# A four-layer graph network on one core: each 1 MB block of the matrix loaded in two halves, with a wait for each half

## The chip, the core and the metric

The kernel runs on one core of a Trainium2 chip. The metric is the device time of one execution in microseconds (us), from start to end. The engines are named as the profile names them: TensorE (PE, its weight loads PEld), VectorE (DVE), ScalarE (ACT), GpSimd (POOL) and SyncE (SP), whose sequencer issues the DMAs that load the matrix.

## What is computed

Four layers pass over the same 5120x5120 float32 matrix `adj`; the node features `x` are 5120x64. Cut to what matters:

```python
e  = concat(par_u[0]*par_u[1]*(diag_u*x_u @ W_u) + x_u, ...)   # users, items alike
h  = adj @ (adj.T @ e)                                         # sweeps 0 and 1
x  = layernorm(x + (layernorm(h)*gamma + beta + x))
w  = adj * adj
for W, b in three layers: y = (w @ y) @ W.T + b                # sweeps 2, 3 and 4
x  = layernorm(x + y)
x  = layernorm(x + 1 - 0.1*x - 0.01*sum(x * (adj @ x)))        # sweep 5
x  = layernorm(x + concat(x, (adj @ x) / (rowsum(adj)+1)) @ W3.T)   # sweep 6
```

So there are seven products of the matrix (or its transpose, or its elementwise square) with a 5120x64 operand, called sweeps. The matrix holds 105 MB and doesn't fit on the chip, so its blocks come from HBM again and again.

## The kernel before

The matrix is cut into 10 x 10 blocks of 512 x 512 float32, 1 MB each. On the host each block is laid out as [128 partitions, 4 tiles, 512], so that a partition's part of a block is one run of 8 KB. On the chip a block sits in one of 18 buffers ("slots"), `slot_sb[q]`, shape [128, 4, 512].

`plan()` writes out 631 steps. A step is the work of TensorE on one block: four matmuls, one for each of the block's four tiles (the profile records two matmuls and two weight loads for each, so a step shows as x8). There are four kinds. THIS adds the block's product to the accumulator of the sweep at hand. NEXT uses the same block, still on the chip, for the sweep that follows. BOTH does the two in one step of twice the columns of weights. TURN transposes half a block of sweep 1 that was loaded early, in sweep 0. A block with its products for two sweeps is thus loaded once; in all 460 blocks are loaded: 85 of `A_natural` and 15 early ones of `A_transposed` in sweep 0, 85 in sweep 1, 55 in each of sweeps 2 to 6. Load numbers below count from 0 in the order of issue.

Row k of a sweep is the set of blocks that make one chunk of 512 results. In sweep 1, row k (from k = 2 on) has ten blocks and ten THIS steps, and k NEXT steps besides, which run two blocks behind and, for the last ones, into the next row.

In sweeps 2, 3 and 4 the matrix is squared: ScalarE squares a block in its slot (L396), and TensorE waits for ScalarE and not for the load. At the end of a row VectorE copies the accumulator (L649, L651), TensorE projects or transposes it (L512, L515), and VectorE with GpSimd computes the norm (L556 to L566), whose result the next sweep needs.

The order on every engine is the order of the code. SP goes through the loads in the order of `bufs`: it waits until the steps that used the slot's former block are done (L356) and, for blocks of sweep 0, until VectorE has summed their rows (L358), and then issues one DMA of 1 MB (L363), whose landing raises `slot_loaded[slot]` by 16. TensorE waits for that semaphore ahead of the first matmul of a step (L462), and so does VectorE ahead of the row sums (L637) and ScalarE ahead of a square (L388).

Of the kernel before, what the change touches and what calls it, by code (L numbers as in the profile page):

```python
# [9 lines left out]
TC = C // P  # L10
# [3 lines left out]
SLOTS = 18  # L14
# [3 lines left out]
THIS, NEXT, BOTH, TURN = 0, 1, 2, 3  # L18
# [161 lines left out]
def layers_kernel(nc, out, Anat, At, x, weights, vecs, diag, par, eye):  # L180
# [5 lines left out]
    steps, bufs, turns, ends = plan()  # L186
# [22 lines left out]
    def needs(st):  # L209

        if st["part"] == TURN:
            return -1
        s = st["sweep"] - (st["part"] == THIS)
        return result_of(s, st["J"]) if s >= 0 else -1
# [10 lines left out]
    next_end = {q[1]: n for (n, part), q in ends.items() if part == NEXT}  # L225

    next_number = {n: m for m, (_, n) in enumerate(sorted(next_end.items()))}

    save_after = {max(k, ends[n, THIS][1]): n for k, n in next_end.items()}
# [7 lines left out]
    def halves(s):  # L237


        t, x = OPERAND[s], OPERAND[s + 1]  # L240
        low, high = slice(0, D), slice(D, P)
        assert abs(t - x) == 1
        return (t, low, high) if t < x else (x, high, low)

    ctx = ExitStack()
    with ctx:
        def sb(name, shape):
            return ctx.enter_context(nc.sbuf_tensor(name, shape, f32))
# [4 lines left out]
        def sem(name):  # L253
            return ctx.enter_context(nc.semaphore(name))

        slot_sb = [sb(f"slot{q}", [P, TC, C]) for q in range(SLOTS)]
# [31 lines left out]
        tr = [ps(f"transposed{q}", [P, C]) for q in range(2)]  # L288
        xT_banks = [acc_next[0], acc_next[1], tr[0], tr[1]]

        slot_loaded = [sem(f"slot{q}_loaded") for q in range(SLOTS)]
        inputs_loaded = sem("inputs_loaded")
        x_loaded = sem("x_loaded")
        x_transposed = sem("x_transposed")
# [45 lines left out]
        @block.sync  # L340
        def _(sp):

            for part, rows in x_parts:
                sp.dma_start(part, x[:, rows, :]).then_inc(x_loaded, 16)
            sp.dma_start(eye_sb[:], eye).then_inc(inputs_loaded, 16)
            sp.dma_start(w_sb[0:D], weights).then_inc(inputs_loaded, 16)
            sp.dma_start(w_sb[D:P], weights).then_inc(inputs_loaded, 16)
            sp.dma_start(v_sb[:], vecs).then_inc(inputs_loaded, 16)
            sp.dma_start(dg_sb[:], diag).then_inc(inputs_loaded, 16)
            sp.dma_start(par_sb[:], par).then_inc(inputs_loaded, 16)  # L350
            for k, b in enumerate(bufs):
                if b["kind"] != "load":
                    continue
                if b["before"] is not None:

                    sp.wait_ge(steps_done, bufs[b["before"]]["last"] + 1)  # L356
                    if b["before"] in rowsum_of_buf:
                        sp.wait_ge(rowsums_done, rowsum_of_buf[b["before"]] + 1)  # L358
                elif b["slot"] in X_SLOTS:

                    sp.wait_ge(e_ready, NT // 8)
                source = Anat if b["s"] == 0 else At
                sp.dma_start(slot_sb[b["slot"]][:], source[b["I"], b["J"]]).then_inc(slot_loaded[b["slot"]], 16)  # L363

        @block.scalar
        def _(act):

            for g in range(NT // 8):
                for h in range(2):
                    act.wait_ge(x_transposed, 2 * g + h + 1)  # L370
                    nc.scalar.copy(xT_sb[:, (2 * g + h) * C:(2 * g + h + 1) * C], xT_banks[(2 * g + h) % 4][0:D, :]).then_inc(xT_copied, 1)

            for t in range(len(turns)):
                if t >= 2:

                    act.wait_ge(steps_done, turned_use[t - 2] + 1)
                for r in range(TC):

                    if r % 2 == 0:
                        act.wait_ge(turn_row_done, t * TC // 2 + r // 2 + 1)  # L380
                    else:
                        act.wait_ge(steps_done, turns[t]["steps"][r // 2] + 1)
                    tile = turns[t]["I"] * TC + r
                    nc.scalar.activation(turned_sb[t % 2][:, r, :], tr[r % 2][:], ACT.Copy,  # L384
                                         accum_out=rowsum[:, turns[t]["J"], tile:tile + 1]).then_inc(turn_row_copied, 1)

            for src, dst, before in squares:
                act.wait_ge(slot_loaded[bufs[src]["slot"]], 16 * bufs[src]["loads"])  # L388
                source = slot_sb[bufs[src]["slot"]]
                if before is not None:  # L390

                    act.wait_ge(steps_done, before + 1)
                if dst != src:

                    act.wait_ge(steps_done, bufs[bufs[dst]["before"]]["last"] + 1)
                nc.scalar.activation(slot_sb[bufs[dst]["slot"]][:], source[:], ACT.Square).then_inc(squares_done, 1)  # L396

            for c in range(NC):
                act.wait_ge(x3_transposed, c + 1)
                if c >= 1:  # L400

                    act.wait_ge(self_projected, c)
                nc.scalar.copy(x3T, tr[0][0:D, :]).then_inc(x3T_copied, 1)  # L403

            for c, i in enumerate(ORDER[SWEEPS - 1]):

                act.wait_ge(x_ready, (SWEEPS - 1) * NC + c + 1)
                act.dma_start(out[:, i * TC:(i + 1) * TC, :], feat[OPERAND[SWEEPS]][:, i * TC:(i + 1) * TC, :]).then_inc(out_stored, 16)

            act.wait_ge(out_stored, 16 * NC)  # L410
# [11 lines left out]
        def _(pe):  # L422
# [23 lines left out]
            for k, st in enumerate(steps):  # L446
                s, n, part = st["sweep"], st["n"], st["part"]
                first = [p for p in (THIS, NEXT) if ends.get((n, p), (None,))[0] == k]

                if needs(st) + 1 > known:  # L450
                    known = needs(st) + 1
                    pe.wait_ge(x_ready, known)
                if st["source"] == "turned":
                    pe.wait_ge(turn_row_copied, (st["turn"] + 1) * TC)
                    a = turned_sb[st["turn"] % 2]
                else:
                    b = bufs[st["buf"]]
                    a = slot_sb[b["slot"]]
                    if st["squared"]:
                        pe.wait_ge(squares_done, square_of[st["buf"]] + 1)  # L460
                    else:
                        pe.wait_ge(slot_loaded[b["slot"]], 16 * b["loads"])  # L462
                if part == TURN:
                    for r in (2 * st["half"], 2 * st["half"] + 1):
                        row = st["turn"] * TC + r
# [15 lines left out]
                if part == BOTH:  # L481
                    low, _, _ = halves(s)
                    bank = acc_next[next_number[n] % 2]
                    for q in range(TC):
                        last = nc.tensor.matmul(bank[:], feats[:, st["J"] * TC + q, low:low + 2, :].rearrange("p b d -> p (b d)"), a[:, q, :],  # L485
                                                start=NEXT in first and q == 0, stop=q == TC - 1 and next_end.get(k) == n)
                elif part in (THIS, NEXT):
                    bank = acc[n % 2] if part == THIS else acc_next[next_number[n] % 2]
                    x_op = feat[OPERAND[s + part]]
                    ends_here = (this_end if part == THIS else next_end).get(k) == n  # L490

                    if part == THIS and n in both_chunk:
                        ends_here = True
                    for q in range(TC):
                        half = slice(D * (q % 2), D * (q % 2) + D)
                        last = nc.tensor.matmul(bank[half, :], x_op[:, st["J"] * TC + q, :], a[:, q, :],  # L496
                                                start=part in first and q < 2, stop=ends_here and q >= 2)
# [44 lines left out]
        def _(dve):  # L542
# [89 lines left out]
            for k, st in enumerate(steps):  # L632
                s, n = st["sweep"], st["n"]
                if k in rowsum_number:

                    b = bufs[st["buf"]]
                    dve.wait_ge(slot_loaded[b["slot"]], 16 * b["loads"])  # L637
                    V.tensor_reduce(rowsum[:, st["I"], st["J"] * TC:(st["J"] + 1) * TC], slot_sb[b["slot"]][:], AX.X, ALU.add).then_inc(rowsums_done, 1)  # L638
                if this_end.get(k) == n:

# [86 lines left out]
```

## Time and profile before

| what | us |
|---|---|
| median of 3 runs | 1354.27 (1354.02 to 1354.70) |
| the profiled execution, its own time | 1353.17 |
| its span in the profile | 1351.0 |
| TensorE matmul busy | 1318.6 (98%) |
| VectorE busy | 494.4 (37%) |
| ScalarE busy | 445.3 (33%) |
| matrix loads: packets' time as a share of the 16 DMA engines' span | 92.0% |

The span runs from the first to the last instruction of the program; 2.2 us of the profiled execution's time lie outside. The profile also splits the span in 40 slices of 33.8 us and gives for each the busy tenths of each engine, TensorE's granted clock, and what the DMA engines moved in GB/s.

### The profile page before, as it was taken

Reading aid. Unit: us, or ns where it says so; the run is one execution under the profiler, and the core shown is the slowest. Engines: PE = TensorE matmul, PEld = TensorE weight load, DVE = VectorE, ACT = ScalarE, POOL = GpSimd, SP = SyncE. Lnnn points to the kernel's source line nnn. Section 1 sums busy time; section 2 is a strip of 40 time slices with the busy share of each in tenths; the row PEclk is TensorE's granted clock in tenths of the full one; section 3 lists DMA queues with packets and bytes.
Section 4 is the critical chain, followed back from the end, with each engine's and each line's share of the span. In section 5 each row is a group of like instructions: output and inputs, shape, how many; then the busy total and the mean of one; then the engine's idle time right before and its main releaser. Section 6 shows DMA issues by size and latency. Waiting matters only on the chain.

```text
span 1351.0 us, 14586 instructions
## 1 busy us (share of the span) xinstructions
PE 1318.6 (98%) x6128; PEld 516.5 (38%) x6128; DVE 494.4 (37%) x726; ACT 445.3 (33%) x351; POOL 50.6 (4%) x55
## 2 busy tenths in 40 slices
PE   7999999999999999999999999999999899999997
PEld 5333434333333333444334443333333344443332
DVE  3999877753223232100111100322112533221433
ACT  2110112111344489655466653055671000000000
POOL 0000000011000000000000000000000000000001
PEclk8999999999999999999999999999999999999999
DMA  9999999999999999999799994999659998879996
GB/s 382 421 422 420 421 421 421 422 421 421 421 421 422 421 412 409 340 318 313 255 381 350 315 321 163 364 412 326 242 175 415 403 323 309 293 242 353 420 420 274
DMA packets 72608, 486.40 MB, mean 360 GB/s; under 512 B 13024, under 2 KB 13408, under 8 KB 13536
## 3 DMA queue, kind: packets, MB, share of 16 engines
q1 hardware_dynamic: 67264, 484.17, 92.0%
q10 hardware_dynamic: 5280, 1.31, 0.4%
q8 instruction: 49, 0.80, 0.2%
q14 instruction: 15, 0.12, 0.0%
HBM read 484.14 MB, written 1.31 MB: 359 GB/s over the span
## 4 chain that ended last, share of the span: by engine, by line
PE 89%; DMA 6%; DVE 2%; issue 1%; POOL 1%; SPq 0%; POOLq 0%; DVEq 0%
PE acc L496 40%; PE acc_next L485 25%; PE acc_next L496 17%; DMA slot<-in_A_transposed 4%; DMA slot<-in_A_natural 2%; PE transposed L470 2%; PE nat L512 1%; PE nat L515 1%; POOL row_rstd L419 1%; PE transposed L537 0%; PE nat L439 0%; PE acc_next L431 0%; PE transposed L526 0%; DMA par_sb<-in_par 0%; PE acc L439 0%
## 5 line engine op out<-in xcount | busy, mean ns | idle before, releaser
L496 PE MATMUL acc<-slot,features 128*64 128x512 f32 x2784 | 636.7, 596 | 7.8 <-DMA slot<-in_A_transposed 4.5
L396 ACT ACTIVATE slot<-slot 128x2048 f32<-128x2048 f32 x210 | 394.8, 1906 | 366.1 <-PE acc L496 151.4
L485 PE MATMUL acc_next<-slot,features 128*128 128x512 f32 x792 | 345.5, 595 | 0.0
L496 PEld LDWEIGHTS acc<-slot,features 128*64 128x64 f32 x2784 | 191.5, 137 | 381.0 <-issue 355.3
L496 PE MATMUL acc_next<-slot,features 128*64 128x512 f32 x1112 | 259.8, 593 | 0.0
L485 PEld LDWEIGHTS acc_next<-slot,features 128*128 128x128 f32 x792 | 148.7, 190 | 187.5 <-issue 184.1
L638 DVE TENSOR_REDUCE rowsums_then_x3T<-slot 128x4 f32<-128x2048 f32 x85 | 189.9, 2281 | 15.1 <-DMA slot<-in_A_natural 14.3
L649 DVE TENSOR_TENSOR acc_sb<-acc,partial 128x512 f32<-128x512 f32 x47 | 32.5, 692 | 443.9 <-issue 201.2
L496 PEld LDWEIGHTS acc_next<-slot,features 128*64 128x64 f32 x1112 | 78.2, 137 | 154.4 <-issue 150.8
L384 ACT ACTIVATE partial<-transposed 128x512 f32<-128x512 f32 x60 | 35.2, 593 | 203.7 <-PE transposed L470 203.7
L419 POOL TENSOR_TENSOR row_rstd<-row_square_sum,minus_half 128x4 f32<-128x4 f32 x50 | 50.3, 1007 | 1297.0 <-DVE row_square_sum L561 1297.0
L651 DVE COPY acc_sb<-acc 128x512 f32<-128x512 f32 x23 | 15.9, 691 | 223.5 <-PE acc L496 180.6
L403 ACT COPY rowsums_then_x3T<-transposed 64x512 f32<-64x512 f32 x10 | 5.8, 578 | 233.0 <-PE transposed L537 197.6
L512 PEld LDWEIGHTS nat<-weights_sb,acc_sb 128*64 128x64 f32 x640 | 25.0, 138 | 29.1 <-DVE acc_sb L649 12.4
L470 PEld LDWEIGHTS transposed<-eye_sb,slot 128*128 128x128 f32 x240 | 26.8, 144 | 17.8 <-issue 17.8
L566 DVE SCALAR_TENSOR_TENSOR features<-work,row_rstd 128x256 f32<-128x256 f32 x40 | 17.0, 426 | 44.8 <-POOL row_rstd L419 44.8
L470 PE MATMUL transposed<-eye_sb,slot 128*128 128x128 f32 x240 | 32.9, 281 | 0.0
L512 PE MATMUL nat<-weights_sb,acc_sb 128*64 128x64 f32 x640 | 25.6, 222 | 4.9 <-DVE acc_sb L649 4.9
L496 PE MATMUL acc<-partial,features 128*64 128x512 f32 x120 | 28.3, 592 | 0.0
L669 DVE COPY partial<-acc_next 128x512 f32<-128x512 f32 x29 | 20.0, 691 | 20.2 <-PE acc_next L496 19.6
L515 PE MATMUL nat<-eye_sb,acc_sb 128*128 128x128 f32 x120 | 19.7, 286 | 4.4 <-DVE acc_sb L649 4.4
L515 PEld LDWEIGHTS nat<-eye_sb,acc_sb 128*128 128x128 f32 x120 | 12.6, 140 | 28.9 <-issue 16.2
(62 smaller groups left out, 310.2 us busy)
## 6 DMA issues: line engine op xcount, KB each, us to landing
slot<-in_A_transposed SPq DMA_DIRECT2D x375, 1024.0 KB, 9.0
slot<-in_A_natural SPq DMA_DIRECT2D x85, 1024.0 KB, 26.6
out<-features ACTq DMA_DIRECT2D x10, 128.0 KB, 15.3
slot<-in_x SPq DMA_DIRECT2D x1, 1024.0 KB, 4.9
slot<-in_x SPq DMA_DIRECT2D x1, 256.0 KB, 5.3
weights_sb<-in_weights SPq DMA_DIRECT2D x2, 112.0 KB, 4.8
vectors_sb<-in_vecs SPq DMA_DIRECT2D x1, 160.0 KB, 4.4
eye_sb<-in_eye SPq DMA_DIRECT2D x1, 64.0 KB, 5.0
```

Source lines behind the costliest of these rows:

```text
L384: nc.scalar.activation(turned_sb[t % 2][:, r, :], tr[r % 2][:], ACT.Copy, accum_out=rowsum[:, turns[t]["J"], tile:tile + 1]).then_inc(turn ...
L396: nc.scalar.activation(slot_sb[bufs[dst]["slot"]][:], source[:], ACT.Square).then_inc(squares_done, 1)
L419: nc.gpsimd.tensor_tensor(r4[:], v4[:], minus_half[:], ALU.pow).then_inc(rstd_ready, 1)
L470: last = nc.tensor.transpose(tr[r % 2][:, q * P:(q + 1) * P], a[:, q, r * P:(r + 1) * P], eye_sb[:])
L485: last = nc.tensor.matmul(bank[:], feats[:, st["J"] * TC + q, low:low + 2, :].rearrange("p b d -> p (b d)"), a[:, q, :], start=NEXT in fir ...
L496: last = nc.tensor.matmul(bank[half, :], x_op[:, st["J"] * TC + q, :], a[:, q, :], start=part in first and q < 2, stop=ends_here and q >= 2)
L512: last = nc.tensor.matmul(nat[m % 2][half, 0, q, :], rows_q[:, half], w_sb[:, PROJECT[ms], :], start=True, stop=True)
L515: last = nc.tensor.transpose(nat_halves[m % 2][:, q, :], rows_q, eye_sb[:])
L566: return V.scalar_tensor_tensor(dst, h1[:], float(D) ** 0.5, bcast4(r4[:]), ALU.mult, ALU.mult)
L638: V.tensor_reduce(rowsum[:, st["I"], st["J"] * TC:(st["J"] + 1) * TC], slot_sb[b["slot"]][:], AX.X, ALU.add).then_inc(rowsums_done, 1)
L649: ins = V.tensor_tensor(copy[:], acc[n % 2][:], partial[:, row_chunk(n), :], ALU.add)
L669: ins = V.tensor_copy(partial[:, i, :], acc_next[m % 2][:])
```

## The change

Each block is loaded with two DMAs in place of one: tiles 0 and 1 of all 128 partitions, then tiles 2 and 3. A DMA now moves 512 KB, and a partition's part of it is a run of 4 KB. Each half has a semaphore of its own for each slot. SP issues both right after each other, with no wait between. TensorE waits for half 0 ahead of the first matmul of a step, and for half 1 ahead of the third (`q == TC // 2`). Steps on squared blocks wait for ScalarE as before. TURN steps, the squares and the row sums need the whole block and wait for both halves. Nothing else moves.

```diff
-        slot_loaded = [sem(f"slot{q}_loaded") for q in range(SLOTS)]
+        slot_loaded = [[sem(f"slot{q}_half{h}_loaded") for q in range(SLOTS)] for h in range(2)]
...
-                sp.dma_start(slot_sb[b["slot"]][:], source[b["I"], b["J"]]).then_inc(slot_loaded[b["slot"]], 16)
+                for h in range(2):
+                    tiles = slice(h * TC // 2, (h + 1) * TC // 2)
+                    sp.dma_start(slot_sb[b["slot"]][:, tiles, :], source[b["I"], b["J"]][:, tiles, :]).then_inc(slot_loaded[h][b["slot"]], 16)
...
-                act.wait_ge(slot_loaded[bufs[src]["slot"]], 16 * bufs[src]["loads"])
+                for h in range(2):
+                    act.wait_ge(slot_loaded[h][bufs[src]["slot"]], 16 * bufs[src]["loads"])
...
+                second_half = None
...
-                        pe.wait_ge(slot_loaded[b["slot"]], 16 * b["loads"])
+                        pe.wait_ge(slot_loaded[0][b["slot"]], 16 * b["loads"])
+                        if part == TURN:
+                            pe.wait_ge(slot_loaded[1][b["slot"]], 16 * b["loads"])
+                        else:
+                            second_half = b
...
                     for q in range(TC):
+                        if second_half and q == TC // 2:
+                            pe.wait_ge(slot_loaded[1][second_half["slot"]], 16 * second_half["loads"])
...
-                    dve.wait_ge(slot_loaded[b["slot"]], 16 * b["loads"])
+                    for h in range(2):
+                        dve.wait_ge(slot_loaded[h][b["slot"]], 16 * b["loads"])
```

On TensorE, in sweep 1 at the end of row 3, the order before is this (a row is one matmul of the program or several alike, with the semaphores that it waits for; `acc` is written by THIS, `acc_next` by NEXT):

```order
L496 MATMUL acc<-slot,features 64x512 [waits slot1_loaded]
L496 MATMUL acc<-slot,features 64x512 x3
L496 MATMUL acc<-slot,features 64x512 [waits slot7_loaded]
L496 MATMUL acc<-slot,features 64x512 x3
L496 MATMUL acc_next<-slot,features 64x512 [waits partial_saved,squares_done]
L496 MATMUL acc_next<-slot,features 64x512 x3
```

and after the change it is:

```order
L510 MATMUL acc<-slot,features 64x512 [waits slot1_half0_loaded]
L510 MATMUL acc<-slot,features 64x512
L510 MATMUL acc<-slot,features 64x512 [waits slot1_half1_loaded]
L510 MATMUL acc<-slot,features 64x512
L510 MATMUL acc<-slot,features 64x512 [waits slot7_half0_loaded]
L510 MATMUL acc<-slot,features 64x512
L510 MATMUL acc<-slot,features 64x512 [waits slot7_half1_loaded]
L510 MATMUL acc<-slot,features 64x512
L510 MATMUL acc_next<-slot,features 64x512 [waits partial_saved,squares_done]
L510 MATMUL acc_next<-slot,features 64x512 x3
```

The same matmuls stand in the same order; each THIS step is cut in two by a wait, and the NEXT step, whose block is squared, is not.

## Rows read from the trace of the kernel before

**Rows 1.** The page: engines, then DMA rate in 40 slices of 33.8 us.

```profile
PE 1318.6 (98%) x6128; PEld 516.5 (38%) x6128; DVE 494.4 (37%) x726; ACT 445.3 (33%) x351; POOL 50.6 (4%) x55
...
GB/s 382 421 422 420 421 421 421 422 421 421 421 421 422 421 412 409 340 318 313 255 381 350 315 321 163 364 412 326 242 175 415 403 323 309 293 242 353 420 420 274
```

**Rows 2.** TensorE's waits: total us, times, longest; whole span, then two windows.

```profile
PEld acc L496 <- DMA slot<-in_A_transposed: 14.9, 14, 1.5
...
PEld acc L496 <- DMA slot<-in_A_natural: 1.2, 3, 0.8
...
PEld acc L496 <- DMA slot<-in_A_transposed: 8.3, 8, 1.4
...
PEld acc L496 <- DMA slot<-in_A_transposed: 5.2, 4, 1.5
```

**Rows 3.** TensorE's timeline, sweep 1: start us, length us, line, xcount, [idle, releaser].

```profile
314.35 1.94 PE L496 MATMUL acc<-slot,features 128*64 128x512 f32 x8 [0.19 <-DMA slot<-in_A_transposed]
...
321.81 1.94 PE L496 MATMUL acc<-slot,features 128*64 128x512 f32 x8 [0.55 <-DMA slot<-in_A_transposed]
...
344.18 1.94 PE L496 MATMUL acc<-slot,features 128*64 128x512 f32 x8 [0.55 <-DMA slot<-in_A_transposed]
345.95 1.89 PE L496 MATMUL acc_next<-slot,features 128*64 128x512 f32 x8
...
369.00 1.89 PE L496 MATMUL acc_next<-slot,features 128*64 128x512 f32 x8
```

**Rows 4.** The same in sweep 6: eleven steps in a row, then the span's end.

```profile
1236.53 19.05 PE L496 MATMUL acc<-slot,features 128*64 128x512 f32 x88
...
1256.54 0.68 PE L537 MATMUL transposed<-weights_sb,rowsums_then_x3T 64*64 64x64 f32 x16
1257.15 1.94 PE L496 MATMUL acc<-slot,features 128*64 128x512 f32 x8
...
1335.43 1.94 PE L496 MATMUL acc<-slot,features 128*64 128x512 f32 x8 [0.61 <-DMA slot<-in_A_transposed]
1338.00 1.94 PE L496 MATMUL acc<-slot,features 128*64 128x512 f32 x8 [0.63 <-DMA slot<-in_A_transposed]
1340.58 1.94 PE L496 MATMUL acc<-slot,features 128*64 128x512 f32 x8 [0.65 <-DMA slot<-in_A_transposed]
```

**Rows 5.** Windows: us, busy time (xcount) by engine, clock, DMA share, GB/s.

```profile
18.00:344.00 326.00, 321.45 (x1590) 127.15 (x1588) 243.40 (x191) 51.53 (x128) 8.06 (x8) 0.98 1.01 421
344.00:490.00 146.00, 145.82 (x684) 49.28 (x686) 39.60 (x90) 68.22 (x37) 10.07 (x10) 1.00 1.01 421
1231.00:1341.00 110.00, 105.98 (x642) 38.29 (x640) 39.82 (x94) 0.58 (x1) 10.07 (x10) 1.00 1.00 407
```

**Rows 6.** DMA packets of 1340:1351, 4.6:5.4, 100:140 and 5:8 us.

```profile
q10 hardware_dynamic: 619, 0.15, 6.1%
...
DMA packets 129, 0.29 MB, mean 367 GB/s; under 512 B 17, under 2 KB 23, under 8 KB 117
...
q1 hardware_dynamic: 129, 0.29, 94.3%
...
DMA packets 2305, 16.82 MB, mean 420 GB/s; under 512 B 254, under 2 KB 254, under 8 KB 254
...
q1 hardware_dynamic: 2302, 16.78, 100.9%
...
DMA packets 895, 0.97 MB, mean 322 GB/s; under 512 B 374, under 2 KB 758, under 8 KB 862
```

**Rows 7.** Line 363, SP's loads: issue time ns and time to landing; windows 286:318, 1231:1316.

```profile
L363 SPq DMA_DIRECT2D slot<-in_A_transposed x13: 432/2133/6273, 284.4 to 317.1; - x13
...
DMA to landing us min/median/max: 26.1/27.1/30.0
...
L363 SPq DMA_DIRECT2D slot<-in_A_transposed x41: 327/328/6545, 1231.6 to 1313.4; - x41
...
DMA to landing us min/median/max: 5.3/20.1/30.8
```

More of the change, by code:

```diff
@@ L494, in _ @@
                     for q in range(TC):
+                        if second_half and q == TC // 2:
+                            pe.wait_ge(slot_loaded[1][second_half["slot"]], 16 * second_half["loads"])
                         half = slice(D * (q % 2), D * (q % 2) + D)
```

## The prediction

> **What bounds the kernel now.** I read the page first: TensorE's matmuls are busy 98% of the span, and the DMA rate stands at 420 to 422 GB/s in nearly every one of the first fourteen slices, then falls, and is back at 420 in the last full slices [rows 1]. Two things are near their limit at once, so the question is which waits for which. TensorE's waits for matrix loads are few: 17 in all, 16.1 us on the weight loads [rows 2], and part of each is a gap that it would have had anyway. Eight of them lie between 300 and 360 us and four at the end; between 360 and 1230 us there is none [rows 2]. The timeline shows their shape. From 314 to 322 us, and again at 344.18, each step starts when its block lands; 321.81 and 344.18 are nine loads apart, so one block takes 22.37 / 9 = 2.486 us, while a step takes 1.72 us (eleven in 19.05, the last one's tail included) [rows 3, 4]. At the end three steps start 2.57 apart for the same reason [rows 4].
>
> So TensorE follows the load stream at two places, load 133 at 344.18 us and the last load, 459, at 1340.58 us. The stream itself follows nobody there: in 18:344 it runs at 421 GB/s with its engines fully taken [rows 5], and a load lands 27 us after its issue because it queues behind ten others [rows 7]. 344.18 us is thus 134 blocks at 2.49 us (333 us) and a start of 11 us. In between TensorE sets the pace.
>
> **Part 1: TensorE may start on half a block.** Where it follows a saturated stream, an early start on one block is used up by the wait for the next; the stream's landing times don't change. What is left is the last block of each such stretch: its first half is done by the time its second half lands, and 0.86 us remain in place of 1.72. Load 133 and load 459 end two stretches: -0.86 twice, **-1.7 us**. The other waits lie inside these stretches or before them, on the same unbroken stream, and give nothing more. Elsewhere blocks are there before their step and a half is worth nothing.
>
> **Part 2: twice as many DMAs with runs of 4 KB in place of 8 KB.** For every block each of the 16 engines now handles sixteen packets of 4 KB and two semaphore writes, where it handled eight of 8 KB and one. The bytes are the same, so what counts is the fixed part of a packet. The trace has packets of several sizes. At the end 619 packets, nearly all of 256 bytes, took 6.1% of 16 engines for 11 us: 10.7 us, 17.3 ns each [rows 6]. In 100:140, 2048 packets of 8 KB and 254 semaphore writes took 100.9% of 640 us; with 9 ns for a write, 314 ns a packet [rows 6]. In 4.6:5.4, 94 packets of 2 KB (117 less 23), 12 of 8 KB, 6 of middle size and 17 writes took 94.3% of 12.8 us, 12.1 us; less 12 x 314, some 0.3 for the six and 0.15 for the writes, 84 ns for one of 2 KB [rows 6]. From 256 bytes to 2 KB that is 67 ns for 1792 bytes, 0.037 ns a byte, and from 2 KB to 8 KB 230 for 6144, the same. The line meets zero bytes at 8 ns. So eight more packets and one more write cost 9 x 8.3 = **0.075 us a block**: 2.56 us in place of 2.49, or 409 GB/s in place of 421.
>
> The bounds. Below: packets overlap a little (a share of 100.9%, rows 6, is more than there is time), which hides 3 ns of each; if it hides the same of each new one, 9 x 5 = 0.045 us. Above: in 5:8 us, with 862 of 895 packets small, the engines moved 0.97 MB in 3 us, where 421 GB/s would need 2.30; 0.70 us x 16 engines / 862 is 13 ns a packet [rows 6], or 0.12 us a block. I take 0.075, since it comes from three sizes on one line.
>
> The Trainium skill weighs this twice. "DMA: Bandwidth & Descriptors", section "Why small descriptors are slow (HBM only)", puts about 3 cycles of bus overhead on a packet; at the 850 MHz of that page's fabric ceiling this is 3.5 ns, an estimated 0.03 us a block and a total of +3.8 us. The same page gives 408.7 GB/s for a lone load stream with 4 KB rows (the paragraph on iDMA reading HBM), which would make it 0.075 us a block again. The rows here show 8 ns, so the sum goes by them.
>
> **Where the 0.075 us fall on the path.** (a) Up to 344.18 us: 134 blocks on a stream with no spare time, 134 x 0.075 = **+10.1 us**. TensorE, which had gained on the stream and lost it again before 300 us, simply follows it for longer. (b) Next is load 142, nine loads on: landed at 344.14 + 22.4 = 366.5, used at 369.00 - 1.72 = 367.3 [rows 3], 0.8 us of lead; nine blocks take 0.68 of it. No new wait. Later rows of sweep 1 have 15 and more steps of 1.72 us for ten blocks, 25.8 us and up against 25.6, so the lead grows again. (c) From there to 1231 us TensorE is the bound and the stream has room (381 to 163 GB/s in most slices from the 17th to the 37th [rows 1]). In 344:490 it still ran at 421 [rows 5], and its lead grew: rows 5 to 9 of sweep 1 have 15 to 19 steps, 25.8 to 32.7 us for ten blocks that take 24.9, some 20 us of lead in all. The 59 blocks of that stretch take 59 x 0.075 = 4.4 us of it, hidden. (d) Sweep 6 starts a stream again: the first of 41 loads, issued at 1231.6, lands after 5.3 us with nothing ahead of it, and the last is issued at 1313.4 and lands some 27 us later [rows 7]. The 40 behind the first cost 40 x 0.075 = **+3.0 us**, and the last one ends the kernel.
>
> **Costed at nothing.** SP issues two DMAs of about 0.33 us for a block [rows 7], 0.66 in 2.56 us, and in less than the 1.72 us of the shortest step; its long issues are the full queue. If halves took 0.43 each it would still fit. Behind the second issue stands only SP's next slot wait, and a full queue covers that: it holds 27 us now and could hold half without running dry. The extra wait in the middle of 352 unsquared steps (98 in sweep 0, 87 in sweep 1, 45, 67 and 55 in sweeps 4 to 6): steps of sweep 6 each begin with just such a wait and follow at 1.73 us [rows 4], so a wait already met costs nothing; weight loads hide it. Bounds 0 to 0.05 us, the latter what a restart costs (1.77 from 344.18 to 345.95 against 1.72, rows 3). Row sums and squares need both halves and get them 0.075 us later per block, as TensorE does; they trail on engines that are 37% and 33% busy [rows 1].
>
> **Sum.** -1.72 + 10.05 + 3.00 = **+11.3 us**. The profiled execution would go from 1353.17 to 1364.5, its span from 1351.0 to 1362.3; the median of the runs lies 1.1 above that execution, so 1354.27 + 11.3 = 1365.6.
>
> **Rivals.**
> 1. The stream's pace is set by something that the packet count doesn't touch (a shared port), so 0 us a block: only the 1.7 us of part 1 remain, 1352.6. For it: 421 GB/s is very flat. Against: 17, 84 and 314 ns on one line.
> 2. The fixed part is mostly overlapped: 0.045 us or less a block, 174 x 0.045 - 1.7 = +6.1 or less, 1356 to 1360.
> 3. The two halves of a block land together, since the engines may interleave both DMAs: then part 1 gives nothing, +13.0, 1367.3. For it: both are issued 0.33 us apart. Against: landings in the trace come one by one at even distances [rows 4].
> 4. The mid-step waits restart TensorE each time: about 290 of the 352 lie where it sets the pace, x 0.05 = 14.5 more, 1380. Against: the eleven steps of rows 4.
> 5. Faster: the pacemaker of the stream is the release of slots by TensorE, not the queue. Then each of the 17 waits could shrink by up to 0.86 us, 14.6 us in all, and the packets' price would fall in slack: down to 1340. It decides if SP waits for a slot while the queue is empty. Against: 27 us from issue to landing [rows 7], which only a full queue makes.
>
> **How the numbers follow.** Forecast 0.70; rival 1 0.07, rival 2 0.10, rival 3 0.06, rival 4 0.04, rival 5 0.03. About 0.2% (2.7 us) is what a measurement of this kernel can tell from no change. Faster by more than that is rival 5: 0.03. Within it are rival 1 and a small part of 2: 0.09. Slower: 0.88. The range takes the bounds of a block's price, 0.045 (1360) to 0.12 (174 x 0.12 - 1.7 = 19.2, 1373.5), and half of rival 2 below: 1358.5 to 1373.5.
>
> **What would show it.** Right: the DMA rate in the first slices at about 409 GB/s; packets of the matrix at about 160 ns; the step of load 133 at about 354 us; TensorE's waits for loads many more and shorter, and spread from 100 us on; none between 380 and 1230. Steps far from the stream still 1.72 us apart. The last load 13 us later. Wrong: a rate still at 421, or more idle time of TensorE where no load is late.

## The result and the profile after

| | before | after |
|---|---|---|
| median, us | 1354.21 (1354.02 to 1354.70, 4 runs) | 1366.19 (1365.76 to 1367.61, 4 runs) |
| profiled execution / its span, us | 1353.17 / 1351.0 | 1365.76 / 1363.7 |

The ratio is 1.0090, with a 95% interval of 1.0072 to 1.0107: the change costs 12.0 us, where 11.3 were forecast, by the medians of four runs each.

The page of the changed kernel, against [rows 1]: TensorE's busy share is down by one point, and the slices from the second to the sixteenth stand at 408 to 410 GB/s, where the second to the fourteenth stood at 420 to 422.

```profile
PE 1327.4 (97%) x6128; PEld 515.1 (38%) x6128; DVE 495.9 (36%) x726; ACT 446.2 (33%) x351; POOL 50.6 (4%) x55
...
GB/s 364 409 409 409 409 409 409 409 409 410 408 409 409 409 409 409 397 329 317 254 372 356 317 320 167 344 409 345 236 182 397 409 326 306 298 245 341 410 411 282
```

The windows of the two stretches in which the load stream sets the pace, and of the one between, against [rows 5] (columns as there). DMA engines are fully taken, as before, and move less.

```profile
18.00:344.00 326.00, 316.80 (x1549) 122.53 (x1549) 243.55 (x189) 49.43 (x126) 7.80 (x8) 0.98 1.03 409
354.00:500.00 146.00, 145.82 (x684) 48.95 (x682) 39.59 (x90) 68.19 (x37) 10.06 (x10) 1.00 1.03 409
1243.00:1354.00 111.00, 107.47 (x636) 37.95 (x632) 38.36 (x91) 0.58 (x1) 10.06 (x10) 0.98 1.02 399
```

The packets of 100:140, against [rows 6]. The 3987 packets of 4 KB (4482 less 495 semaphore writes) took 102.4% of 640 us, that is of 16 engines over 40 us, less 9 ns a write: 163 ns each, where the line through the sizes of before gives 314 - 4096 x 0.037 = 162.

```profile
DMA packets 4484, 16.37 MB, mean 409 GB/s; under 512 B 495, under 2 KB 495, under 8 KB 4482
...
q1 hardware_dynamic: 4482, 16.33, 102.4%
```

TensorE's waits for loads, for the whole span and then for 0:140, 140:300, 300:380 and 1230:1370, against [rows 2]. There are 63 in place of 17 (one of them reaches over the edge of a window and stands in two), in 380:1230 still none, and they begin before 140 us.

```profile
PEld acc L510 <- DMA slot<-in_A_transposed: 29.0, 33, 1.2
...
PEld acc L510 <- DMA slot<-in_A_natural: 18.2, 30, 1.1
...
PEld acc L510 <- DMA slot<-in_A_natural: 6.8, 9, 1.1
...
PEld acc L510 <- DMA slot<-in_A_natural: 12.5, 22, 1.1
...
PEld acc L510 <- DMA slot<-in_A_transposed: 20.5, 24, 1.2
...
PEld acc L510 <- DMA slot<-in_A_transposed: 8.5, 9, 1.2
```

TensorE's timeline at load 133 and at the last load, against [rows 3] and [rows 4]. A step now shows as twice x4, each half starting as its half block lands (352.47 is the second half of load 132, 353.76 and 355.02 are the two of load 133). Load 133 starts at 353.76 (before: 344.18) and the NEXT step behind it at 355.93 (345.95): +9.98. The last step starts at 1352.75 and its second half at 1354.11 (the whole step before: 1340.58), and the last projection at 1356.04. In between nine steps of sweep 6 in a row take 15.67 us, 1.74 each with the last one's tail, so the wait in the middle costs nothing.

```profile
352.47 1.08 PE L510 MATMUL acc<-slot,features 128*64 128x512 f32 x4 [0.20 <-DMA slot<-in_A_transposed]
353.76 1.08 PE L510 MATMUL acc<-slot,features 128*64 128x512 f32 x4 [0.21 <-DMA slot<-in_A_transposed]
355.02 1.08 PE L510 MATMUL acc<-slot,features 128*64 128x512 f32 x4 [0.18 <-DMA slot<-in_A_transposed]
355.93 1.89 PE L510 MATMUL acc_next<-slot,features 128*64 128x512 f32 x8
...
1270.56 15.67 PE L510 MATMUL acc<-slot,features 128*64 128x512 f32 x72
...
1352.75 1.08 PE L510 MATMUL acc<-slot,features 128*64 128x512 f32 x4 [0.22 <-DMA slot<-in_A_transposed]
1354.11 1.08 PE L510 MATMUL acc<-slot,features 128*64 128x512 f32 x4 [0.28 <-DMA slot<-in_A_transposed]
1356.04 0.69 PE L526 MATMUL nat<-weights_sb,acc_sb 128*64 128x64 f32 x16 [0.85 <-DVE acc_sb L664]
```

The last projection of the kernel before:

```profile
1343.37 0.69 PE L512 MATMUL nat<-weights_sb,acc_sb 128*64 128x64 f32 x16 [0.85 <-DVE acc_sb L649]
```

SP's loads in 296:328, against [rows 7]: a half lands 15.6 us after its issue, where a whole block took 27.1.

```profile
DMA to landing us min/median/max: 15.0/15.6/16.7
```

### The profile page after: what moved, and what is told of

It is laid out like the page before. It is cut to its first block, busy times and chain, and to the rows that moved or that the text cites. A ratio compares the mean times of both kernels' runs of the same rounds, so it can differ in the third digit from the quotient of the medians.

```text
span 1363.7 us, 15233 instructions
## 1 busy us (share of the span) xinstructions
PE 1327.4 (97%) x6128; PEld 515.1 (38%) x6128; DVE 495.9 (36%) x726; ACT 446.2 (33%) x351; POOL 50.6 (4%) x55
## 4 chain that ended last, share of the span: by engine, by line
PE 86%; DMA 8%; DVE 2%; SPq 2%; issue 1%; POOL 0%; POOLq 0%; DVEq 0%
PE acc L510 38%; PE acc_next L497 25%; PE acc_next L510 17%; DMA slot<-in_A_natural 5%; DMA slot<-in_A_transposed 4%; PE transposed L480 2%; SPq L366 2%; PE nat L526 1%; PE nat L529 1%; PE transposed L551 0%; POOL row_rstd L423 0%; PE nat L443 0%; PE transposed L540 0%; PE acc_next L435 0%; DMA par_sb<-in_par 0%
## 5 line engine op out<-in xcount | busy, mean ns | idle before, releaser
L510 PE MATMUL acc<-slot,features 128*64 128x512 f32 x2784 | 645.3, 600 | 9.9 <-DMA slot<-in_A_transposed 4.3
## 6 DMA issues: line engine op xcount, KB each, us to landing
slot<-in_A_natural SPq DMA_DIRECT2D x170, 512.0 KB, 15.6
```

## The experiments

The diffs are against the kernel before unless said otherwise. All medians come with the kernel before on the same chip, whose medians were 1354.16 (first four), 1354.68 (next four) and 1354.63 (last three).

**Packets of 4 KB, with nothing else changed.** One DMA, one semaphore and one wait a block; only the run length is halved, by the layout in HBM.

```diff
-        return np.ascontiguousarray(m.reshape(NC, TC, P, NC, C).transpose(3, 0, 2, 1, 4))
+        return np.ascontiguousarray(m.reshape(NC, 2, TC // 2, P, NC, C).transpose(4, 0, 1, 3, 2, 5))
...
-                sp.dma_start(slot_sb[b["slot"]][:], source[b["I"], b["J"]]).then_inc(...)
+                sp.dma_start(slot_sb[b["slot"]][:].rearrange("p (h t) c -> p h t c", h=2),
+                             source[b["I"], b["J"]].rearrange("h p t c -> p h t c")).then_inc(...)
```

> The kernel before with one DMA and one wait per block as ever, but the block laid out in HBM as two halves, so that a partition's 8 KB arrive as two runs of 4 KB. Theory A (the packets' fixed part, 8 to 9 ns each, is what costs): the same stream as in the changed kernel, 409 GB/s and about 2.56 us a block, and none of the early start, so 1366.2 + 1.7 = 1367.9 us, and above before by 13 to 14. Theory B (it is the number of DMAs, their issue or their completion, and not the packets): as before, 1354.2, with 421 GB/s.

Measured 1366.32 us (1365.25 to 1367.08), ratio 1.0086 (1.0073 to 1.0099). Theory B falls: with the number of DMAs unchanged nearly all of the loss is there, +12.2. It is 1.6 below what theory A gave, of which some 0.6 lie at the start of the stream (below); the other 1.0 is open. The kernel with halves and one wait, which waits just as this one does, took 1368.99 beside it (below): with runs of 4 KB the second DMA cost 2.7 us by these medians, and the step of load 133 starts at 354.18 here and at 355.94 there. The rate in 100:140:

```profile
DMA packets 4226, 16.34 MB, mean 408 GB/s; under 512 B 246, under 2 KB 246, under 8 KB 4222
```

**Packets of 2 KB.** The same with four runs a block.

```diff
+        return np.ascontiguousarray(m.reshape(NC, TC, P, NC, C).transpose(3, 0, 1, 2, 4))
...
+                sp.dma_start(slot_sb[b["slot"]][:], source[b["I"], b["J"]].rearrange("t p c -> p t c")).then_inc(...)
```

> One DMA and one wait per block as before, but the block laid out in HBM as four tiles, so a partition's 8 KB arrive as four runs of 2 KB. If each packet has a fixed part of about 8.3 ns and 2 KB take 84 ns, a block costs 24 x 8.3 = 0.20 us more than before: 2.70 us, 389 GB/s. Up to load 133 that is 134 x 0.20 = 26.8 us, then loads 134 to 142 take 1.8 us against 0.8 of lead (+1.0), and the 40 of sweep 6 another 8.0: +36, about 1390 us. If the price of runs were a matter of 4 KB against 8 KB only (or of the splitting of the host's layout), 1366 to 1370 again.

Measured 1395.31 us (1393.55 to 1396.38), ratio 1.0299 (1.0283 to 1.0315), +40.6. In 18:344 the stream runs at 387 GB/s:

```profile
18.00:344.00 326.00, 299.77 (x1469) 117.20 (x1468) 237.41 (x172) 43.74 (x123) 6.06 (x6) 0.98 1.05 387
```

Three kernels now give the price of a packet by the rate alone. A block takes 2.491 us at 421 GB/s, 2.564 at 409 and 2.710 at 387. Eight more packets for each engine cost 0.073 us, sixteen further ones 0.146: 9.1 ns each, both times. The forecast's 8.3 ns from a handful of packets was a little low, and so was +36 here.

**Two DMAs a block with runs of 8 KB.** First with the lower and the upper 64 partitions, then with the even and the odd ones. Waits are for both (32 a load).

```diff
+                for h in range(2):
+                    rows = slice(h * P // 2, (h + 1) * P // 2)
+                    sp.dma_start(slot_sb[b["slot"]][rows], source[b["I"], b["J"]][rows]).then_inc(...)
```

> Two DMAs per block, split by partitions (64 each) and not by tiles, so runs stay 8 KB; both raise the slot's one semaphore, and every wait is for both. Theory A: one more semaphore write of 9 ns a block and engine, 174 x 0.009 = +1.6 us, 1355.8, rate about 420 GB/s. Theory B: the loss of the changed kernel without its early start, 1367 to 1368.

Both theories missed: six runs took 1703 to 1905 us. So wide a spread gives no ratio, but the trace shows where the time goes: packets as large as before, engines fully taken (share 1.02), and only 227 GB/s.

```profile
18.00:344.00 326.00, 222.25 (x855) 80.97 (x855) 156.61 (x85) 23.65 (x72) 0.00 (x0) 0.79 1.02 227
...
q1 hardware_dynamic: 1387, 9.05, 101.2%
```

1105 packets of 8 KB (1387 less 282 of the small ones) took 101.2% of 640 us: 582 ns each in place of 314. So this kernel could not weigh a second DMA. The next one does:

```diff
+                for h in range(2):
+                    sp.dma_start(slot_sb[b["slot"]][h::2], source[b["I"], b["J"]][h::2]).then_inc(...)
```

> Two DMAs per block again with runs of 8 KB and both on the slot's one semaphore, but one takes the even partitions and the other the odd ones, in place of the lower and the upper 64. If the collapse to 227 GB/s in the kernel split by lower and upper partitions came from which partitions a DMA covers: about 420 GB/s, and the price of a second DMA alone, 1.6 us by its semaphore write, or 2.7 by the difference of the two kernels with 4 KB runs: 1356 to 1357. If any DMA of 64 partitions is slow: near 227 GB/s and 1700 us again.

Measured 1355.63 us (1353.46 to 1356.38), ratio 1.0006 (0.9997 to 1.0015), and 421 GB/s:

```profile
18.00:344.00 326.00, 320.29 (x1579) 126.32 (x1578) 242.52 (x190) 51.60 (x128) 8.07 (x8) 0.98 1.01 421
```

With runs of 8 KB a second DMA a block, with its issue, its semaphore writes and the waits, costs 0.95 us of 1355 by the medians; the interval reaches from nothing to 2 us. The collapse came from which partitions a DMA covers, not from their number.

**One wait for both halves** (against the changed kernel).

```diff
-                        if part == TURN:
-                            pe.wait_ge(slot_loaded[1][b["slot"]], 16 * b["loads"])
-                        else:
-                            second_half = b
+                        pe.wait_ge(slot_loaded[1][b["slot"]], 16 * b["loads"])
```

> The changed kernel, but TensorE waits for both halves ahead of the first matmul of a step. My account of part 1: the early start is worth half a step, 0.86 us, at load 133 and at the last load, so 1366.2 + 1.7 = 1367.9. If the halves landed together, or if the early start were worth nothing: 1366.2. If it were worth something at each of the some 60 waits: 1375 and more.

Measured 1368.99 us (1367.80 to 1372.06), 2.8 above the changed kernel as first timed. Since that was another session, both were run again, and beside them the changed kernel with the early start at five of its steps only:

```diff
+EARLY_START = (133, 142, 457, 458, 459)
...
-                        if part == TURN:
+                        if part == TURN or load_number[st["buf"]] not in EARLY_START:
```

> The changed kernel again, on the same chip as its two variants, for the size of part 1: 1366.2.

> The changed kernel with one wait for both halves again, on the same chip: by my account 1.7 above the changed kernel; by the first run of it 2.8 above.

> The changed kernel, all blocks in halves, but only the steps of loads 133, 142, 457, 458 and 459 wait half by half; all others wait for both halves at once. If the early start counts only where a stretch on the stream ends: as the changed kernel, 1366.2, and 1.7 to 2.8 below the kernel with one wait. If it counts at each wait a little: near the kernel with one wait, 1368 to 1369.

The changed kernel 1367.09 (1365.91 to 1367.24), ratio 1.0090 (1.0076 to 1.0103); with one wait 1370.31 (1368.63 to 1371.22), ratio 1.0111 (1.0096 to 1.0127); with five early starts 1367.55 (1365.10 to 1370.06), ratio 1.0093 (1.0078 to 1.0108). By the medians one wait costs 2.8 and 3.2 us, and five of some 350 early starts bring about as much as all; but the intervals overlap, and the five-step kernel's runs reach up to 1370.06, so the times alone fix neither the size nor the place. The traces do. With one wait, in the second trace of it, the step of load 133 starts when the whole block is there and the NEXT step follows 1.74 us later, where in the changed kernel it follows 0.91 us after the second half; the last projection follows 2.78 us after the last load's step starts, where in the changed kernel it follows 1.93 us after the second half (1354.11 to 1356.04). That is 0.83 and 0.85 us, 1.7 together.

```profile
355.52 1.94 PE L507 MATMUL acc<-slot,features 128*64 128x512 f32 x8 [0.62 <-DMA slot<-in_A_transposed]
357.26 1.92 PE L507 MATMUL acc_next<-slot,features 128*64 128x512 f32 x8
...
1358.70 1.94 PE L507 MATMUL acc<-slot,features 128*64 128x512 f32 x8 [0.76 <-DMA slot<-in_A_transposed]
1361.48 0.69 PE L523 MATMUL nat<-weights_sb,acc_sb 128*64 128x64 f32 x16 [0.84 <-DVE acc_sb L661]
```

With five early starts the end is the changed kernel's, 1.93 us:

```profile
1353.46 1.08 PE L512 MATMUL acc<-slot,features 128*64 128x512 f32 x4 [0.28 <-DMA slot<-in_A_transposed]
1355.39 0.69 PE L528 MATMUL nat<-weights_sb,acc_sb 128*64 128x64 f32 x16 [0.85 <-DVE acc_sb L666]
```

**The halves for three loads only.** Whole blocks as before, and loads 133, 142 and 459 alone in two halves, then the same in quarters.

```diff
+PIECES = {133: 2, 142: 2, 459: 2}        # then 4, 4, 4
...
+                pieces = PIECES.get(load_number[k], 1)
+                for h in range(pieces):
+                    tiles = slice(h * TC // pieces, (h + 1) * TC // pieces)
+                    done = (piece_loaded[load_number[k]][h], 16) if h < pieces - 1 else (slot_loaded[b["slot"]], 16)
+                    sp.dma_start(slot_sb[b["slot"]][:, tiles, :], source[b["I"], b["J"]][:, tiles, :]).then_inc(*done)
...
                     for q in range(TC):
+                        if q in waits_at:
+                            pe.wait_ge(*waits_at[q])
```

> The kernel before with whole blocks, but loads 133, 142 and 459 alone come in two halves with a semaphore each, and only their steps wait half by half. My account: 1.7 us of early start less three blocks' dearer packets (0.2 us) = -1.5, 1352.7, the last matmul step ending 0.8 earlier after its load. If the early start is used up by something else: 1354.2.

Measured 1352.18 us (1351.13 to 1354.68, 11 runs), ratio 0.9988 (0.9979 to 0.9996), -2.0 by the medians. The NEXT step behind load 133 starts at 345.20 in place of 345.95 [rows 3], and the last projection at 1342.71, where it stood at 1343.37. That is 0.66 us in this one execution, where two early starts of 0.8 to 0.86 should give 1.6: by 1062 us the lead had shrunk from 0.75 to 0.28 in a stretch at half clock (the three steps at 1053.61 took 7.04 us; in the kernel before they took 5.37). The gain as a whole rests on the 11 runs.

```profile
345.20 1.89 PE L513 MATMUL acc_next<-slot,features 128*64 128x512 f32 x8
...
1053.61 7.04 PE L513 MATMUL acc<-slot,features 128*64 128x512 f32 x24
...
1342.71 0.69 PE L529 MATMUL nat<-weights_sb,acc_sb 128*64 128x64 f32 x16 [0.85 <-DVE acc_sb L666]
```

> As the kernel with three split loads, but loads 133, 142 and 459 come in four quarters of 2 KB runs, and their steps wait for each quarter. After the last quarter 0.43 us of matmuls remain in place of 1.72: -1.29 at two places, less three blocks at +0.2 us for their packets and writes: -2.0, 1352.2, that is 0.4 below the kernel with three halves. If a wait between single matmuls breaks their pairing or costs a restart: no better than the halves, or worse.

Measured 1353.02 us (1351.33 to 1354.77, 11 runs), against 1354.68 beside it: ratio 0.9988 (0.9979 to 0.9997), the same as with halves. The further 0.4 us can't be told from nothing in 11 runs. These are the two versions that beat both kernels, by 0.12%, with an interval of 0.03 or 0.04 to 0.21%.

**One slot less.**

```diff
-SLOTS = 18
-X_SLOTS = (16, 17)
+SLOTS = 17
+X_SLOTS = (15, 16)
```

> The kernel before with 17 slots in place of 18 (x then lies in the last two of these). If the stream is paced by its own queue, one slot less is taken from blocks that only queue, and both stretches stay as they are: 1354.2, 421 GB/s. Rival 5 (release of slots sets the pace): the stream falls below 421 GB/s, 1/18 less in flight, up to 5% slower in the two stretches, some 1370.

Measured 1356.79 us (1355.26 to 1358.42), ratio 1.0017 (1.0008 to 1.0026), +2.1: slower, but not as rival 5 has it. In 18:344 the stream keeps its 421 GB/s. It runs thinner in 490:540, 387 GB/s where the kernel before has 407, but TensorE is busy for all 50 us of that window in both.

```profile
490.00:540.00 50.00, 50.00 (x257) 18.76 (x252) 15.54 (x31) 48.08 (x27) 2.02 (x2) 1.00 0.98 387
18.00:344.00 326.00, 320.88 (x1584) 126.81 (x1583) 243.09 (x190) 51.27 (x127) 8.07 (x8) 0.98 1.01 421
```

The profiled execution is 4.3 us longer than that of the kernel before, and its timeline shows where. At 872 us it is only 0.3 late (872.12; 871.82 before, shown at the end of this text), and some 1.8 after a stretch at half clock that begins there. At the eleven steps of [rows 4] it is 2.0 late (1238.52, before 1236.53). But the 41 loads of sweep 6 begin at 1235.3, where they began at 1231.6, 3.7 late, and the last step is 4.4 late (1345.02, before 1340.58). So the slot counts in sweep 6: beyond TensorE's own delay its stream starts 1.7 us later, about one step of 1.72, as if each load waited for the slot of one step further on. The last 0.7 is open.

```profile
872.12 0.69 PE L512 MATMUL nat<-weights_sb,acc_sb 128*64 128x64 f32 x16 [1.92 <-DVE acc_sb L649]
...
1345.02 1.94 PE L496 MATMUL acc<-slot,features 128*64 128x512 f32 x8 [0.65 <-DMA slot<-in_A_transposed]
```

```profile
L363 SPq DMA_DIRECT2D slot<-in_A_transposed x41: 327/328/6551, 1235.3 to 1317.8; - x41
```

## Why the prediction held, and where it was off

**What bounds the kernel.** Right. The pace was said to be the stream's up to load 133 and from 1231 us on, and TensorE's in between. In the changed kernel all waits for loads lie where the stream leads. Rival 5, slots as the pacemaker, is out in the first stretch: one slot less left the rate at 421. That a slot counts at all, at the start of sweep 6's stream, I had not seen.

**Part 2, the packets.** Right in mechanism and nearly in size: 409 GB/s were forecast and measured, and 0.075 us a block stand against 0.073. Packets of 4 KB alone bring +12.2, of 2 KB +40.6, and a second DMA with runs of 8 KB +1 by the medians, 2 at most. Rivals 1 and 2 fall with that: 0.045 us a block would be 413 GB/s. The bus overhead of 3 cycles a packet that the Trainium skill gives in "DMA: Bandwidth & Descriptors", "Why small descriptors are slow (HBM only)", gave an estimate of +3.8 us; with 9.1 ns a packet measured, the rows decide against it. The 408.7 GB/s that the Trainium skill gives on the same page, in "iDMA fabric — 4 AXI ports for 8 engines, asymmetric across TPBs", for a lone load stream with 4 KB rows agrees with the 409 here.

**The term up to load 133.** The NEXT step behind it is 9.98 us late, where 10.05 - 0.86 = 9.2 was forecast. The missing 0.8 (1.1 at the measured 0.073 us a block) lies at the start of the stream. In 8:12 us the changed kernel moves 324 GB/s, the kernel before 408, and from 12 us on both hold their rates, 411 and 426 in 12:16 (columns as in rows 5):

```profile
8.00:12.00 4.00, 3.52 (x17) 2.94 (x18) 0.76 (x4) 1.73 (x3) 0.00 (x0) 1.00 0.97 324
```

The same window of the kernel before:

```profile
8.00:12.00 4.00, 3.63 (x18) 2.94 (x18) 0.83 (x4) 1.73 (x3) 0.00 (x0) 1.00 0.99 408
```

of the one with one DMA and 4 KB runs:

```profile
8.00:12.00 4.00, 3.65 (x18) 3.05 (x19) 0.78 (x4) 1.73 (x3) 0.00 (x0) 1.00 1.00 386
```

and of the one with two DMAs, even and odd partitions:

```profile
8.00:12.00 4.00, 3.78 (x18) 3.10 (x19) 0.67 (x4) 1.86 (x4) 0.00 (x0) 1.00 0.99 406
```

84 GB/s over 4 us are 0.34 MB, or 0.8 us of stream. I had costed SP's issues at nothing, because two fit into 2.56 us, and they are not what is missing here either: the DMA engines are busy for 97% of 8:12, and a half issued in it lands 11.4 us later by the median, so there is work ahead of it. What is longer is the packet. The 316 packets of 4 KB (354 less 38 semaphore writes) took 97.0% of 64 us, less 9 ns a write: 195 ns each, where it is 163 in 100:140.

```profile
DMA packets 354, 1.29 MB, mean 324 GB/s; under 512 B 38, under 2 KB 38, under 8 KB 354
...
q1 hardware_dynamic: 354, 1.29, 97.0%
...
slot<-in_A_natural SPq DMA_DIRECT2D x8, 512.0 KB, 11.4
```

One DMA of 4 KB runs loses little there (386), and two of 8 KB runs lose next to nothing (406), so it takes both together; why, these runs don't tell. The forecast took one price of a packet for the whole stream, and that is the term it missed.

**Part 1, the early start.** Right in place, sign and size: the traces show 0.83 us at load 133 and 0.85 at the last load, where twice 0.86 was forecast. The pairs of runs show 2.8 and 3.2 by medians, the three split loads 2.0. What lies above 1.7 I put down to the clock, with the evidence below; it isn't shown. Rival 3, halves that land together, is out: in the rows after, half blocks start 1.3 us apart.

**The stretch of sweep 6.** Forecast +3.0 less 0.86. The last projection starts at 1356.04 in place of 1343.37, +12.67, of which 9.98 came from the first stretch, 0.49 from a stretch at half clock (the granted clock is 0.83 in 1060:1070, where it was 1.00 before; the step at 1062.49 before starts at 1072.96), and 2.2 from here, as forecast.

```profile
1060.00:1070.00 10.00, 6.73 (x30) 2.62 (x30) 6.53 (x16) 0.58 (x1) 2.01 (x2) 0.83 1.02 408
```

**Costed at nothing.** The waits in the middle of a step are free (nine steps in 15.67 us), so rival 4 is out. Leads in the middle of the kernel hid what they were to hide: none of the 63 waits lies in 380:1230.

So the sum of +11.3 against +12.0 (by the spans +12.7) leaves out two things: 0.8 us at the start of the stream, where I had no term, and 0.5 us of clock in the profiled execution. The forecast had neither, so that the number came out within 1.4 us rests on both being small.

## What to carry to other kernels

In this kernel, starting on half a block paid only on the last block of a stretch in which the load stream sets the pace; inside it, the next block's arrival takes the gain back. Where DMA engines are saturated, count packets before splitting a transfer: here each further packet cost an engine 9.1 ns, and 8 to 4 KB a partition cost 3% of the rate, while a second DMA with the same runs cost 1 us of 1355 with runs of 8 KB and 2.7 with runs of 4 KB. If a split is wanted for latency, split only the loads that end such a stretch.

## What I had not expected

**Partitions of a DMA.** Two DMAs of 64 adjacent partitions each halve the rate (227 GB/s, 582 ns a packet of 8 KB); even and odd partitions keep all of it (421). The Trainium skill's page "DMA: Bandwidth & Descriptors", in "The descriptor swizzle", says that a transfer of 128 partitions gives each engine a port of its own, even ports for the lower 64 partitions and odd ones for the upper. Sixteen engines on half of the ports would look as measured; no run here shows the ports themselves.

**What the queue holds.** A block of 1 MB landed 27.1 us after its issue, about 11 DMAs at 2.49 us; a half landed after 15.6 us, about 12 at 1.28. So halves nearly halve what is queued ahead, and no stretch of the full stream ran dry for it. That looks like a queue that counts DMAs, but the other kernels don't bear it out. A block in one DMA of 4 KB runs landed after 18.5 us, about 7 DMAs at 2.56, and one of the two DMAs of even or odd partitions, with half as many packets as a block in one DMA of 8 KB runs, after 21.9 us, about 18 at 1.25. So neither DMAs nor bytes are what it counts: the more packets a DMA has, the fewer DMAs lie ahead of it. In 286:318, the first and then the second of these kernels:

```profile
DMA to landing us min/median/max: 18.1/18.5/21.0
```

```profile
DMA to landing us min/median/max: 20.5/21.9/22.9
```

**TensorE's clock after a wait.** After an idle time of 1.92 us, for VectorE, TensorE sometimes runs at half clock for a while, and sometimes not. The kernel with one DMA and 4 KB runs did near 882 us. Windows, then the timeline, of that kernel:

```profile
882.00:887.00 5.00, 5.00 (x30) 1.71 (x29) 3.06 (x8) 0.00 (x0) 1.01 (x1) 0.66 1.02 407
```

```profile
881.81 0.69 PE L513 MATMUL nat<-weights_sb,acc_sb 128*64 128x64 f32 x16 [1.92 <-DVE acc_sb L650]
882.33 3.35 PE L497 MATMUL acc<-slot,features 128*64 128x512 f32 x8
```

The kernel before, after the same wait at the same place of the program, did not:

```profile
871.82 0.69 PE L512 MATMUL nat<-weights_sb,acc_sb 128*64 128x64 f32 x16 [1.92 <-DVE acc_sb L649]
872.34 1.89 PE L496 MATMUL acc<-slot,features 128*64 128x512 f32 x8
```

The granted clock is 0.66 of 2.4 GHz over those 5 us, so part of them ran at 1.2 GHz, and the first step took 3.35 us in place of 1.89. The stretches timed here cost up to 1.7 us each where TensorE sets the pace, and nothing where a later wait for the stream takes it up. It comes and goes from kernel to kernel and, as the mean granted clocks suggest, from run to run: of the 27 runs of the kernel before in one session (1352.5 to 1356.8 us) the eleven with a mean clock of 0.989 took 1355.4 on average, the seven with 0.992 or more 1353.8. Both traces of the halves with one wait have it near 884 us, worth 1.7 us, while neither trace of the changed kernel has it there. Here 882:892 of the second one-wait trace; in both traces of the changed kernel the granted clock of this window is 1.00.

```profile
882.00:892.00 10.00, 8.84 (x48) 3.22 (x50) 5.59 (x12) 0.00 (x0) 1.01 (x1) 0.83 1.03 411
```

This would account for the part of the 2.8 us that the early start doesn't. Whether the early start prevents the slow stretch, or the runs merely fell so, is open, but other traces speak against a tie: the kernel with three loads in quarters starts early and has the stretch after the same wait, here in 870:880, and the kernel before has neither.

```profile
870.00:880.00 10.00, 8.85 (x48) 3.22 (x50) 5.58 (x12) 0.00 (x0) 1.01 (x1) 0.83 1.02 426
```
